# Two transposes ahead of a load, row statistics in five steps, slot rows one slot earlier

## The edit

In the first block the queue issues batch 0's two key transposes after the first third of the rest of X, and its two query transposes after the second third; the output bias and projection weights, then the first halves of the experts' weights, follow as before. The second mask load stands ahead of the second context load. GpSimd splits batch 1's keys before it adds the output bias to batch 0's rows, and cuts its first piece of weights after batch 1's queries are split. In phase -1 the 24 tiles' statistics are taken in the last five steps (4 or 5 tiles each) where they were taken in all eight (3 each). In the last block the queue asks for the rows of slot s+3, where it asked for those of slot s+2, ahead of the weights of slot s+2; GpSimd copies the rows' owners one slot earlier too. The number of buffers is the same.

```diff
@@ -266,6 +266,7 @@
             return psum_o if b == NB - 1 and t == 1 else psum_m
 
         PHASES = range(-2, NB + 1)
+        MEASURED_IN = 5
         assert 2 * (NB + 2) == PIECES * CUT_BESIDE_ATTENTION
         LN_BEGIN, LN_END = 6, 6
 
@@ -328,11 +329,18 @@
             load_ctx(0)
             load_mask(0)
             sp.dma_start(X[:, b0:b1, :], x_view[:, b0:b1, :]).then_inc(s_x[1], 16)
+            load_mask(1)
             load_ctx(1)
-            load_mask(1)
-            for c in range(3):
+
+            def load_rows(c):
                 w = (c1 - c0) // 3
                 sp.dma_start(X[:, c0 + c * w:c0 + (c + 1) * w, :], x_view[:, c0 + c * w:c0 + (c + 1) * w, :]).then_inc(s_x[2], 16)
+
+            load_rows(0)
+            turn_k(0)
+            load_rows(1)
+            turn_q(0)
+            load_rows(2)
             sp.dma_start(bo_bc[:], d["L0_xattn_b_out"].rearrange("(a n) -> a n", a=1).to_broadcast([P, D])).then_inc(s_x[2], 16)
             sp.dma_start(woT[:], d["wo0T"].rearrange("(k p) e -> p k e", p=P)).then_inc(s_x[2], 16)
 
@@ -342,7 +350,7 @@
             for B in PHASES:
                 if real(B + 1):
                     turn_mask(B + 1)
-                if real(B + 2):
+                if real(B + 2) and B > -2:
                     turn_k(B + 2)
                     turn_q(B + 2)
                 if real(B + 1):
@@ -427,20 +435,23 @@
             for B in PHASES:
                 if real(B + 2):
                     set_live(B + 2)
-                if B >= -1:
+                if B >= 0:
                     cut_piece(pool, g.cut, 2 * (B + 1))
                 if real(B + 1):
                     values(B + 1)
                 if real(B + 2):
                     split_q(B + 2)
                 if B == -2:
+                    split_k(B + 3)
                     for s in range(2):
                         pool.memset(v_ones[s][:, :, :, DH:VW], 1.0).then_inc(s_set, 1)
+                if B == -1:
+                    cut_piece(pool, g.cut, 0)
                 if real(B + 2):
                     add_bias(B + 2)
                 if B >= -1:
                     cut_piece(pool, g.cut, 2 * (B + 1) + 1)
-                if real(B + 3):
+                if real(B + 3) and B > -2:
                     split_k(B + 3)
             pool.wait_ge(g.mlp["scaled"], 1)
             pool.tensor_scalar(g.mlp["w2q"][:], g.mlp["w2"][:].rearrange("p k f -> p (k f)"), ROUND, ROUND, ALU.add, ALU.subtract).then_inc(g.mlp["w2_rounded"], 1)
@@ -850,10 +861,11 @@
                         v.wait_ge(s_x[1], 16)
                         measure(*GROUPS[1])
                         norm_begin(1)
-                    if B == -1:
+                    if B == -1 and hp >= HP - MEASURED_IN:
                         v.wait_ge(s_x[2], 80)
                         lo, hi = GROUPS[2]
-                        measure(lo + (hi - lo) * hp // HP, lo + (hi - lo) * (hp + 1) // HP)
+                        step = hp - (HP - MEASURED_IN)
+                        measure(lo + (hi - lo) * step // MEASURED_IN, lo + (hi - lo) * (step + 1) // MEASURED_IN)
                     if B == -1 and hp == HP - 1:
                         norm_begin(2)
 
@@ -1867,9 +1879,11 @@
             first_weights(0, 1)
             second_weights(0, 1)
 
+            slot_rows(0, 2)
             for s in range(NSLOT - 1):
+                if s + 3 < NSLOT:
+                    slot_rows(*divmod(s + 3, PERIOD))
                 if s + 2 < NSLOT:
-                    slot_rows(*divmod(s + 2, PERIOD))
                     first_weights(*divmod(s + 2, PERIOD))
                 if s >= 1:
                     second_weights(*divmod(s + 1, PERIOD))
@@ -1912,9 +1926,10 @@
             own(0)
             own(1)
             pool.wait_ge(e_out, 16 * CHUNKS)
+            own(2)
             for s in range(NSLOT):
-                if s + 2 < NSLOT:
-                    own(s + 2)
+                if s + 3 < NSLOT:
+                    own(s + 3)
                 add_rows(s)
             pool.wait_ge(e_sa, 16 * TILES)
```

## What the kernel has to compute

```python
x = x + _L0_xattn_ref(ctx, ctx, _layernorm(x), mask, W_out, b_out)        # values, keys, query
#   scores = q.k per head (16 heads of 16), masked, softmax(scores / 16), times v, then W_out, b_out
x = x + _L0_ffn_ref(_layernorm(x), w1, b1, w2, b2)                        # int8 / uint8 rounding, relu
x = x + _L1_xattn_ref(_layernorm(x), ctx, ctx, Wq, bq, Wk, bk, Wv, bv, Wo, bo)
x = x + _L1_ffn_ref(_layernorm(x), Wfc_s, bfc_s, Wproj_s, bproj_s, Wr, Wfc, bfc, Wproj, bproj)
#   shared(x) + sum over the top 2 of 8 experts of gate * (gelu(x Wfc + bfc) Wproj + bproj)
```

## The kernel as it stood

| what | before |
|---|---|
| time, median of 3 runs | 1292.04 us (1291.15 to 1297.92) |
| profiled execution: its time, and its span | 1290.28 us, 1288.5 us |
| mean granted TensorE clock | 0.961 of full speed |
| busy share of the span: PE, DVE, ACT, POOL | 88%, 65%, 46%, 45% |
| chain that ended last: PE; adds to the output (DMA out_x); slot rows (DMA moe_rows) | 33%; 7%; 3% |
| DMA, mean over the span; in the first fortieth (32.2 us) | 167 GB/s; 287 GB/s |

### Its profile

How to read it: one execution, slowest core, us unless ns; L and a number is a source line. 1 busy time by engine, 2 the same in 40 slices (tenths; PEclk the granted TensorE clock), 3 DMA queues, 4 the chain that set the end, 5 groups by cost and what they waited for, 6 DMA issues and landing times. The chain is left out here.

```text
span 1288.5 us, 27824 instructions
## 1 busy us (share of the span) xinstructions
PE 1138.7 (88%) x9970; PEld 862.2 (67%) x9970; DVE 836.7 (65%) x2627; ACT 587.5 (46%) x1065; POOL 576.0 (45%) x644
## 2 busy tenths in 40 slices
PE   0699999998677979979569999998999999999996
PEld 0144444444323658867458888887898888988895
DVE  4999999998697742237364686555656565666663
ACT  1288888887544723235028433333333343433331
POOL 6487778786540047966000006660233323333333
PEclk9999999999699989999677999999999999999998
DMA  9478877875420035620449033326989899888884
GB/s 287 84 175 164 179 170 169 163 163 176 132 66 2 1 98 172 201 116 1 132 135 239 4 112 112 113 101 219 274 246 282 252 273 266 270 262 257 270 260 99
DMA packets 180758, 215.66 MB, mean 167 GB/s; under 512 B 91936, under 2 KB 163488, under 8 KB 168112
## 3 DMA queue, kind: packets, MB, share of 16 engines
q1 hardware_dynamic: 167360, 197.42, 52.9%
q0 software_dynamic: 13296, 16.92, 6.7%
HBM read 143.86 MB, written 50.38 MB: 151 GB/s over the span
## 5 line engine op out<-in xcount | busy, mean ns | idle before, releaser
L2056 PE MATMUL banks<-moe_w,moe_hT 128*128 128x256 f16 x2472 | 278.5, 273 | 0.0
L2056 PEld LDWEIGHTS banks<-moe_w,moe_hT 128*128 128x128 f16 x2472 | 241.6, 98 | 27.9
L1965 ACT ACTIVATE moe_hf<-banks,moe_b 128x256 f32<-128x256 f32 (+1 forms) x440 | 178.5, 457 | 170.2 <-PE banks L2043 169.2
L1908 POOL DMA_INDIRECT out_x<-moe_y,slot_owner x71 | 116.9, 1646 | 270.7 <-DMA out_x<-moe_y,slot_owner 163.8
L747 DVE CUSTOM_DVE_ANT_0 masked<-banks,mask_bias 128x256 f32<-128x256 f32 x512 | 185.9, 420 | 30.7 <-PE banks L569 27.0
L2043 PE MATMUL banks<-moe_rT,moe_w 128*128 128x256 f16 (+1 forms) x1872 | 194.3, 264 | 0.0
L2043 PEld LDWEIGHTS banks<-moe_rT,moe_w 128*128 128x128 f16 x1872 | 170.4, 98 | 17.9
L479 ACT ACTIVATE probsT<-banks 128x1024 f32<-128x1024 f32 x128 | 130.7, 1021 | 48.8 <-PE banks L600 48.8
L2177 DVE TENSOR_TENSOR moe_hT<-moe_hf,moe_hT 128x512 f16<-128x512 f32 (+1 forms) x220 | 145.4, 661 | 7.6
L569 PE MATMUL banks<-kT,qT 48*128 48x256 f16 x512 | 92.2, 285 | 48.5 <-DMA qT<-q_split 30.0
L1894 POOL DMA_INDIRECT slots_x<-moe_xn,pos x64 | 64.1, 1002 | 140.7 <-DVE pos L2255 109.6
(11 more groups left out here) (336 smaller groups left out, 1783.1 us busy)
## 6 DMA issues: line engine op xcount, KB each, us to landing
moe_w<-moe_halves SPq DMA_DIRECT2D x80, 1024.0 KB, 5.1
moe_halves<-half_parts SPq DMA_DIRECT2D x18, 1024.0 KB, 6.2
slots_x<-empty_row SPq DMA_DIRECT2D x1, 9230.0 KB, 47.5
moe_rows<-slots_x SPq DMA_DIRECT2D x32, 260.0 KB, 6.5
half_rows<-in_L_ffn_Wfc SPq DMA_DIRECT2D x8, 1024.0 KB, 8.5
half_rows<-in_L_ffn_Wproj SPq DMA_DIRECT2D x8, 1024.0 KB, 8.4
moe_b<-in_L_ffn_bproj SPq DMA_DIRECT2D x39, 128.0 KB, 6.2
ctx_rows<-in_ctx SPq DMA_DIRECT2D x16, 256.0 KB, 3.1
```

Source lines behind the costliest of these rows:

```text
L1908: pool.indirect_dma_start(out=out_rows, out_offset=bass.IndirectOffsetOnAxis(ap=owner[:, s, t:t + 1], axis=0), in_=y[s % 2][:, t, :], in_o ...
L1965: ins = act.activation(hf[p][:, j, 0:width], src, ACT.Gelu_apprx_tanh, bias=b1[buffer][:, j:j + 1], scale=1.0 / WSCALE)
L2056: ins = pe.matmul(OUT[p][:, t * D:(t + 1) * D], hT[p][:, x, j, t * P:(t + 1) * P], w2[buffer][:, w, j, :], start=(j == 0 and (w, x) == PAR ...
```

## Measured

Change in run time: -1.0%.

The changed kernel takes 1277.41 us (median of 7 runs, 1272.08 to 1284.97) against 1291.15 us for the kernel before on the same chip (7 runs, 1287.57 to 1297.92): a ratio of 0.990 with an interval of 0.9875 to 0.9924, so 13 us or 1% faster. The profiled execution took 1276.42 us, its span is 1274.6 us.

A forecast was written before the change was run, and what follows sets the result against it. The prediction took the start of attention as bound by the queue's order and phase -1 by VectorE; 1292 us less 7.5 at the front and 3 in the slots gave 1281.5 us, range 1275.5 to 1289.

The forecast's parts named there:

- 7.5 us at the front: Start of attention: phase -1 ends 6.5 to 9 us earlier and later phases follow; counted as 7.5 us less.
- 3 us in the slots: Last block: TensorE idled 7.5 us for row loads; rows requested one slot earlier save a counted 3 us.
- the adds to the output ... may take back part of the rest: I count 3: Slots: adds run one slot after another at about TensorE's pace, 7% of the chain, leaving 3 us of gain.
- the wait for slot 2: Slots: the first wait for rows, 2.8 us, stays, since its request comes no earlier.
- The first product: Start of attention: TensorE's first product, at 30.01 us before, comes at 19 to 22 us.
- the end of phase -1: Start of attention: phase -1, bound by VectorE, ends near 40 to 42.5 us rather than 48.9.
- the arrival of the rest of X: Start of attention: the rest of X and small weights land at 24 to 27 us, where it was 20.12.
- about 15.5 us for five steps: Phase -1: five steps with about 4.8 tiles of statistics each take about 15.5 us.
- two weight loads: Queue at the start: key transposes were issued behind all of X and two weight loads, holding it 9.81 us.

## Afterwards

### Why the prediction was right, and where its sum was off

The prediction was 1281.5 us, faster, by 7.5 us at the front (the start of attention) and 3 us in the slots of the last block; measured were 1277.41 us against 1291.15. The direction and both mechanisms held. One term was mis-sized: the slots.

- **The main cause is that TensorE waits less in two places, for the first keys and queries and for the rows of slots.** With the slots' part alone (each slot's rows asked for one slot earlier) the kernel took 1282.21 us against 1289.44 (ratio 0.9948), 6.7 us less with an interval of 4.0 to 9.5; with the first block's part alone 1285.16 us (ratio 0.9967), 4.3 us less, 1.7 to 7.0. The intervals overlap, so which of the two is larger is not shown.
- **In the slots, TensorE had waited for rows because the queue asked for them too late.** Behind slot 2, the third, it idled 4.8 us ahead of turning rows before the change, and not at all in the five traces with the new order. In the profiled pair the slots fell from 399.0 to 391.2 us, 6.5 us of it TensorE's idle time (9.2 to 2.7) and 1.3 us its own busy time, but this pair flatters them: a late scatter had made TensorE wait 4.4 us just ahead. In three traces with a scatter of the usual length they took 394.2 to 394.7 us, 4.3 to 4.8 less than before, and from the first scatter to the end the new order took 4.8 us less in the mean of the traces. The other 2 us of the 6.7 lie within the interval and were not located.
- **What made the request late** shows at a half slot. The kernel before, queue and turnings around one (second weights' bias, rows' request, turning):

```profile
1021.44 0.69 DVE L2300 SCALAR_TENSOR_TENSOR moe_y<-banks,moe_b 128x512 f32<-128x512 f32 x1 [3.41 <-DMA out_x<-moe_y,slot_owner]
...
1022.85 0.33 SPq L1843 DMA_DIRECT2D moe_b<-in_L_ffn_bproj  x1
...
1023.30 0.38 SPq L1851 DMA_DIRECT2D moe_rows<-slots_x  x1
...
1029.99 0.66 PE L2028 MATMUL banks<-ident,moe_rows 128*128 128x128 f32 x4 [0.44 <-DMA moe_rows<-slots_x]
```

  The request goes out behind the second weights, which wait for an output (1021.44), and 6.7 us ahead of the turning; a load of rows took 6.4 us in the median. A turn, from one turning of rows to the next, lasts 10.9 us for whole slots (0.44 + 5.24 + 5.24), and the request goes out 2.3 us into it (at 1023.30 here, in the turn that began at 1021.03), so 8.6 us are left and hide the load. Beside a half slot a turn lasts 8.4 us (0.44 + 2.68 + 5.24), and the 6.1 us that are left do not. The kernel after, the request and the turning of the slot at the same place:

```profile
1003.11 0.38 SPq L1863 DMA_DIRECT2D moe_rows<-slots_x  x1
...
1019.41 0.60 PE L2043 MATMUL banks<-ident,moe_rows 128*128 128x128 f32 x4
```

  The lead is 16.3 us, and no idle time stands before the turning. A run with the queue's order alone, GpSimd's copies of owners left where they were, took 1282.60 us, the same: it is the order of the queue. The Trainium skill's page DMA: Bandwidth & Descriptors, section Rules for kernel authors, says to issue a DMA early and wait for it late; this case agrees, with the 4.8 us of waits behind slot 2 gone. No run varied the distance further.
- **The step that failed: "the adds to the output ... may take back part of the rest: I count 3".** They took nothing back. VectorE waited 10.1 us in total for buffers held by adds after the change and 7.4 before, but none of it reached TensorE: behind slot 2 its list of waits is empty. That the chain of waits ran along the adds (7% before, 1% after) said that they were as long as the products, not that they would bind once the rows came in time. What did take something back is the wait for slot 2, said to stay at 2.8 us: it was 4.0 to 4.3 us in the three traces with the new order and a usual scatter (2.8 to 3.8 in the three with the old order), and the product behind it took 7.8 to 7.9 us (6.4 to 6.7). Its rows were turned 7.1 to 7.5 us after they were asked for with the next slot's request right behind, and 6.1 to 6.8 us after without; that the two loads slow each other is the likely reason, but no run tested it. So TensorE's idle time in the slots fell by 3.6 us (9.2 to 5.6) with a usual scatter, near the 3 that were counted, but by a reason that was not in the count: that is luck. The time fell by 6.7 us with this part alone.
- **The front was right in its mechanism, and in part by luck in its numbers.** The first product was put at 19 to 22 us and came at 21.3 (22.7 to 23.3 in the other traces with this front); the end of phase -1 at 40 to 42.5 and it came at 41.3. That sum was the arrival of the rest of X, put at 24 to 27 us, and about 15.5 us for five steps. X came later, at 28.1, and from the first statistics to phase 0's first product only 13.2 us passed, so two errors cancelled. (The key transposes had stood behind three loads of weights and one of a bias, not behind two weight loads; the sum does not use that.) The gain was put at 7.5; it was 6.9 us at the first weighing and after it, unchanged through the 242.29 us that follow, and about 5 and 6 us in the other two traces with this front and five steps. Made alone, with the transposes held in the queue for 5.8 and 5.9 us in its trace rather than 4.1 and 5.1, the front's part gave 4.3 us in the time.
- **The five steps are a part of it.** With the statistics in all eight steps and everything else changed, VectorE idled 4.5 us for X, the first weighing came 4.1 us later and the median was 1279.57 us against 1276.57. Without the five steps the early transposes brought the first weighing to 59.0 and 59.9 us, 1 to 2.5 us ahead of the 60.8 to 61.5 of the traces with the old front; with them it came at 53.9 to 56.0. In the time this is less sharp: with the first block's part alone, eight steps cost 1.3 us more than five, and still took 3 us less than before.
- **What took the front's gain from 8.4 us at the start of phase 0 to 6.9 us** is phase 0's opening, 12.6 us with five steps in every trace and 11.0 with eight. The last step measures five tiles (1.72 us) and not three (1.07), ahead of the normalisation. And GpSimd is now at work beside the normalisation. TensorE's two waits for VectorE's maxima in these steps grew from 2.2 and 0.9 us to 2.7 and 1.9, which is the 1.5 us. The kernel before, then after, VectorE's two small products of that normalisation, and after, GpSimd beside them:

```profile
55.55 0.18 DVE L718 TENSOR_TENSOR ln_a<-rstd 128x24 f32<-128x24 f32 x1
55.77 0.18 DVE L719 TENSOR_TENSOR ln_a<-ln_a,ln_b 128x24 f32<-128x24 f32 x1
```

```profile
47.31 1.16 POOL L155 TENSOR_TENSOR half_parts<-half_rows,half_parts 128x512 f16<-128x512 f32 x1
...
47.66 0.84 DVE L729 TENSOR_TENSOR ln_a<-rstd 128x24 f32<-128x24 f32 x1
...
48.41 0.61 POOL L417 COPY v_ones<-ctx_rows 128x512 f32<-128x512 f32 x1
...
48.54 0.52 DVE L730 TENSOR_TENSOR ln_a<-ln_a,ln_b 128x24 f32<-128x24 f32 x1
```

  The same two instructions took 1.36 us rather than 0.36, and 0.36 again with eight steps, where GpSimd was idle beside them. They ended at 48.50 and 49.06 us, just as the GpSimd instructions beside them did (48.47 and 49.02). The Trainium skill's page GPSIMD Engine Reference, section 1. Specifications, says that GpSimd shares its memory interfaces with VectorE and contends with instructions that have two inputs in that memory; the two rows agree.
- **Open: the scatter.** In the profiled execution of the changed kernel the 64 scatters of rows took 100.5 us against 95.3, ended after the products beside them, and left TensorE idle for 4.4 us. It is not the front's doing: with the slots' part alone it took 101.6 us, with the front alone 94.8, and in a second trace of the whole change its first and last issue lay 94.2 us apart, as before (94.3). It was long in two of the five traces with the new order of requests and in none of the three with the old one, too few to say that they are linked. What makes it long in some executions was not found.

### What to carry to other kernels

When one queue issues everything in program order, look at what each request stands behind and at the shortest turn it has to bridge, not the mean one: here a load of 6.4 us, asked for 2.3 us into a turn, was hidden by turns of 10.9 us and not by those of 8.4 us. If a load that the start depends on is moved ahead of another, the work that needs the other must move back as well, or the engine waits for that one. A chain of waits that follows one resource does not show that this resource will bind after the change; ask whether anyone downstream waits for it. When a wait moves from one stage to the one before it, judge the change over both: the slots alone seemed to gain 7.8 us, and with the stage before them 4.4.

### What the runs showed of the hardware beside this

A wait of TensorE ahead of the slots cost more than its length, because the granted clock was lower behind it. In the kernel after, behind 4.4 us of idle time, the first turnings and the first product:

```profile
868.36:871.59 3.23, 1.73 (x8) 1.30 (x9) 0.98 (x3) 0.60 (x1) 0.29 (x2) 0.54 1.12 370
871.59:878.90 7.31, 7.30 (x49) 5.58 (x47) 3.63 (x8) 3.12 (x7) 0.00 (x0) 0.74 0.93 330
```

The last three numbers of a line are the granted clock (0.54 of full speed in the first stretch, near the lower of its two levels, 1.2 and 2.4 GHz; 0.74 in the second, a mean of both), the DMA share and GB/s. At the full clock such a product took 5.24 us; here it took 7.3 us at 0.74 of it, so 2 us were added to the wait. And a pair of DMA transposes of keys or queries, whose issue holds the queue for 2.6 to 2.7 us when little else is on its way, held it in the first 35 us for 4.1 to 9.8 us behind loads that were still running: a transpose that is ready early still delays what is issued after it.
